# Seven block products in place of eight for the upward products of two MLPs

## The edit

Two neighbouring blocks of hidden rows form a pair. The weights of a pair (256 rows x 512 features) are seen as a 2 x 2 matrix of quarters, and the tokens (512 features x 2 sequences) as another one. Where eight products of quarters were summed, seven are now formed (Strassen's scheme in Winograd's form), from four sums of weight quarters (VectorE) and four sums of token quarters (GpSimd, once for each MLP). The sums are split into high and low parts like everything else. The results are put together from two PSUM banks: ScalarE copies three intermediate values to SBUF, and VectorE forms three of the four output blocks by additions; the fourth is left in PSUM. Pairs 2 to 7 of fc1, gate and up go this way; the first four blocks of each stay as they were. A matmul of the new scheme has 256 moving columns. The downward products are unchanged in number but are placed, in halves of two token tiles, between the seven products, at distances of two pairs (layer 0) and one pair (layer 1). In layer 1 the token values are also kept unrounded for the sums (`keep_tokens`). In lay_out the weights are reordered on the host, where one order replaces another. New buffers lie over buffers of the attention stages.

```diff
-ANGLES_AT = 7
-LAG0, LAG1 = 5, 3
+ANGLES_AT = 3
+FAST0, FAST1 = 2, 2
+LAG0, LAG1 = 6, 2
+SUMS = 4
+QUARTER = 2 * P
...
+WIDE_STAGES = (ATTENTION0, MLP0, MLP1)
...
+SUMMED = [n for n, (key, at, _) in enumerate(STREAM) if key in ("fc1", "gate", "up") and at // PIECE >= (FAST0 if key == "fc1" else FAST1)]
+
+
+def hidden_column(j, k):
+
+    return j // 2 * PIECE + (k if j % 2 else CC + (k + 2) % CC) * P
...
+    def used_width(self, n):
+
+        return 3 * QUARTER if n in SUMMED else STREAM[n][2]
+
+    def make_sums(self, dve, n):
+
+        e = SUMMED.index(n)
+        raw, out = self.raw[n % RING], self.sum_raw[e % SUMS]
+        a11, a12, a22, a21 = [raw[:, i * QUARTER:(i + 1) * QUARTER] for i in range(4)]
+        s1, s2, s3, s4 = [out[:, i * QUARTER:(i + 1) * QUARTER] for i in range(4)]
+        dve.wait_ge(*self.arrival(n))
+        dve.wait_ge(*self.sum_freed[e])
+        dve.tensor_tensor(s3, a11, a21, ALU.subtract).then_inc(self.sum_step, 1)
+        dve.tensor_tensor(s1, a21, a22, ALU.add).then_inc(self.sum_step, 1)
+        dve.wait_ge(self.sum_step, 4 * e + 1)
+        dve.tensor_tensor(s2, a22, s3, ALU.subtract).then_inc(self.sum_step, 1)
+        dve.wait_ge(self.sum_step, 4 * e + 3)
+        dve.tensor_tensor(s4, a12, s2, ALU.subtract).then_inc(self.sum_step, 1)
+
+    def split_sums_high(self, act, n):
+        e = SUMMED.index(n)
+        act.wait_ge(self.sum_step, 4 * e + 4)
+        act.activation(self.sum_high[e % SUMS][:, :], self.sum_raw[e % SUMS][:, :], ACT.Copy).then_inc(self.sum_high_ready, 1)
+
+    def split_sums_low(self, dve, n):
+        e = SUMMED.index(n)
+        dve.wait_ge(self.sum_high_ready, e + 1)
+        dve.tensor_tensor(self.sum_low[e % SUMS][:, :], self.sum_raw[e % SUMS][:, :], self.sum_high[e % SUMS][:, :].bitcast(F32),
+                          ALU.subtract).then_inc(self.sum_low_ready, 1)
...
-        width = STREAM[n][2]
+        width = self.used_width(n)
         act.wait_ge(*self.arrival(n))
         act.activation(self.high[n % RING][:, 0:width], self.raw[n % RING][:, 0:width], ACT.Copy).then_inc(self.high_ready, 1)
...
     def split_low(self, dve, n):
-        width = STREAM[n][2]
+        width = self.used_width(n)
         dve.wait_ge(self.high_ready, self.splits.index(n) + 1)
+        if n in SUMMED:
+            dve.wait_ge(self.sum_step, 4 * SUMMED.index(n) + 4)
         dve.tensor_tensor(self.low[n % RING][:, 0:width], self.raw[n % RING][:, 0:width], self.high[n % RING][:, 0:width].bitcast(F32),
                           ALU.subtract).then_inc(self.low_ready, 1)
...
-USES += [(kind, j) for j in range(HALVES1, NJ) for kind in ("gate", "up")]
+USES += [(kind, j) for j in range(HALVES1, 2 * FAST1) for kind in ("gate", "up")]
+USES += [(bank, 1, q) for q in range(FAST1, NJ // 2) for bank in "PR"]
...
+                def token_sums(m, stage):
+
+                    pool.wait_ge(h32_ready[0], h32_count(stage, 1))
+                    pool.wait_ge(h32_ready[1], h32_count(stage, 1))
+                    b11, b21, b12, b22 = [h32_of(stage, b)[:, pair, :, :].rearrange("p i l -> p (i l)") for b in range(NB) for pair in range(2)]
+                    t1, t3, t2, t4 = [t_raw[:, i, :] for i in range(4)]
+                    pool.tensor_tensor(t1, b12, b11, ALU.subtract).then_inc(m.t_sum, 1)
+                    pool.tensor_tensor(t3, b22, b12, ALU.subtract).then_inc(m.t_sum, 1)
+                    pool.wait_ge(m.t_sum, 1)
+                    pool.tensor_tensor(t2, b22, t1, ALU.subtract).then_inc(m.t_sum, 1)
+                    pool.wait_ge(m.t_sum, 3)
+                    pool.tensor_tensor(t4, b21, t2, ALU.subtract).then_inc(m.t_sum, 1)
...
+                def keep_tokens(b):
+
+                    for pair in range(2):
+                        act.wait_ge(hl_ready, 4 * MLP1 + 2 * b + pair + 1)
+                        for i in range(2):
+                            c = 2 * pair + i
+                            ins = act.activation(h32_of(MLP1, b)[:, pair, i, :], bank("h", MLP1, b, pair)[:, i * L:(i + 1) * L], ACT.Copy,
+                                                 scale=mod1[:, 1, c, b:b + 1])
+                        ins.then_inc(h32_ready[pair], 1)
...
+                def high_pair(m, q):
+                    act.wait_ge(m.act_ready, 2 * q + 2)
+                    wait(act, m.down_ready, 2 * q + 2 - len(m.parts))
+                    act.activation(pair_parts(m, q)[0], act32[:, :, :], ACT.Copy).then_inc(m.uh_ready, 2)
+
+                def token_high(m, i, after):
+                    act.wait_ge(m.t_sum, after)
+                    act.activation(t_high[:, i, :], t_raw[:, i, :], ACT.Copy).then_inc(m.t_high, 1)
+
+                def keep_first(n, m, q, first, width):
+                    act.wait_ge(m.products, 7 * (q - first) + 1)
+                    act.activation(first_product[:, 0:width], bank("P", n, q)[:, 0:width], ACT.Copy).then_inc(m.snapped, 1)
+
+                def keep_middle(n, m, q, first, width):
+                    act.wait_ge(m.products, 7 * (q - first) + 3)
+                    wait(act, m.summed, 3 * (q - first))
+                    act.activation(middle_sum[:, 0:width], bank("P", n, q)[:, 0:width], ACT.Copy).then_inc(m.snapped, 1)
+
+                def keep_seventh(n, m, q, first, width):
+                    act.wait_ge(m.products, 7 * (q - first) + 4)
+                    act.activation(seventh[:, 0:width], bank("R", n, q)[:, 0:width], ACT.Copy).then_inc(m.snapped, 1)
+
+                def gelu_pair(q):
+
+                    act.wait_ge(m0.summed, 3 * (q - FAST0) + 3)
+                    act.wait_ge(m0.ul_ready, 2 * q)
+                    act.activation(act32[:, 0, :], blocks0[:, 0:2, :].rearrange("p b l -> p (b l)"), ACT.Gelu_apprx_tanh, bias=b1[:, 2 * q:2 * q + 1])
+                    act.activation(act32[:, 1, 0:L], blocks0[:, 2, :], ACT.Gelu_apprx_tanh, bias=b1[:, 2 * q + 1:2 * q + 2])
+                    act.wait_ge(m0.products, 7 * (q - FAST0) + 7)
+                    act.activation(act32[:, 1, L:2 * L], bank("P", 0, q)[:, 0:L], ACT.Gelu_apprx_tanh, bias=b1[:, 2 * q + 1:2 * q + 2])\
+                        .then_inc(m0.act_ready, 2)
+                    high_pair(m0, q)
+
+                def silu_pair(q):
+                    act.wait_ge(m1.summed, 3 * (q - FAST1) + 3)
+                    act.wait_ge(m1.act_ready, 2 * q)
+                    act.activation(gate_blocks[:, 0:3, :], blocks1[:, :, 0, :], ACT.Silu).then_inc(m1.gate_ready, 1)
+                    act.wait_ge(m1.products, 7 * (q - FAST1) + 7)
+                    act.activation(gate_blocks[:, 3, :], bank("P", 1, q)[:, 0:L], ACT.Silu).then_inc(m1.gate_ready, 1)
...
+                for q in range(FAST1, NJ // 2):
+                    keep_first(1, m1, q, FAST1, C)
+                    if q + 1 < NJ // 2:
+                        stream.split_high(act, gate_pieces[q + 1])
+                        stream.split_high(act, up_pieces[q + 1])
+                    keep_middle(1, m1, q, FAST1, C)
+                    if q + 1 < NJ // 2:
+                        stream.split_sums_high(act, gate_pieces[q + 1])
+                    keep_seventh(1, m1, q, FAST1, C)
+                    stream.split_high(act, down_pieces[q])
+                    if q + 1 < NJ // 2:
+                        stream.split_sums_high(act, up_pieces[q + 1])
+                    silu_pair(q)
+                    high_pair(m1, q)
...
-                def mlp(m, key, hidden_step, halves):
-                    summed = 0
-                    for s in range(halves, NJ):
-                        hidden_step(s)
-                        if s >= m.lag and not summed:
-
-                            pe.wait_ge(m.act_ready, halves)
-                        for j in range(summed, s - m.lag + 1):
-                            down(m, key, j).then_inc(m.down_ready, 1)
-                            summed += 1
-
-                    for b in range(NB):
-                        for j in range(NJ - m.lag, NJ):
-                            down(m, key, j, range(b * TB, (b + 1) * TB))
+                def half_down(m, key, j, part):
+                    if j == 0:
+
+                        pe.wait_ge(m.act_ready, TB * (part + 1) if m is m0 else part + 1)
+                    done = down(m, key, j, range(TB * part, TB * part + TB))
+                    if part:
+                        done.then_inc(m.down_ready, 1)
+
+                def quarter_products(out, weight, tokens_of, first, last):
+
+                    for kk in range(2):
+                        done = split_products(pe, out, [w[:, kk * P:(kk + 1) * P] for w in weight], [t[kk] for t in tokens_of],
+                                              first and kk == 0, last and kk == 1, True)
+                    return done
+
+                def feature_pair(pair, b):
+                    return [[part[:, 2 * pair + i, columns(b)] for i in range(2)] for part in (hh, hl)]
+
+                def token_sum(i):
```

(150 more changed lines are left out.)

182 lines of the change are left out of this document (142 added, 40 removed).

## The computation

```python
# layer 0: _ln(x) is normalised over the 512 features; Wfc1 is 2048 x 512, Wfc2 512 x 2048
h = _gelu_tanh((_ln(x) * (scale2 + 1.0) + shift2) @ Wfc1.T + bfc1)
x = x + (h @ Wfc2.T + bfc2) * gamma2
...
# layer 1: Wg and Wu are 2048 x 512, Wd is 512 x 2048
h = ada_rms(x, time_emb, ln2_w, ln2_tw)
mlp = jax.nn.silu(h @ Wg.T) * (h @ Wu.T) @ Wd.T
return res + mlp
```

## The kernel as it stood

| | |
|---|---|
| time, median of 3 executions | 454.72 us (452.9 to 455.84) |
| span of the profiled execution, slowest core | 452.8 us (cores: 443.9 to 452.8) |
| TensorE matmul busy | 421.4 us, 93% |
| VectorE busy | 258.5 us, 57% |
| ScalarE busy | 196.7 us, 43% |
| GpSimd busy | 97.4 us, 22% |
| chain of waits that ended last, TensorE's share | 73% |
| mean granted TensorE clock on that core | 0.970 |

### Its profile

How to read it: one execution, slowest core, us unless ns; L and a number is a source line. 1 busy time by engine, 2 the same in 40 slices (tenths; PEclk the granted TensorE clock), 3 DMA queues, 4 the chain that set the end, 5 groups by cost and what they waited for, 6 DMA issues and landing times.

```text
span 452.8 us, 6491 instructions; the slowest of 8 cores (443.9 to 452.8 us)
## 1 busy us (share of the span) xinstructions
PE 421.4 (93%) x2380; PEld 333.6 (74%) x2380; DVE 258.5 (57%) x589; ACT 196.7 (43%) x423; POOL 97.4 (22%) x93
## 2 busy tenths in 40 slices
PE   5699997987979799999999988998999999999997
PEld 4598875765658788888887865667988888888885
DVE  0569699997876584543346777746354244244222
ACT  2155276785542394644301578721543242242220
POOL 0101235698351700000001456620000000000000
PEclk9779999996999899999999898999999999999999
DMA  5999582400001632222404130012231341330002
GB/s 150 309 210 142 157 260 115 141 1 1 2 1 38 242 93 94 93 94 69 137 2 145 44 108 33 1 48 76 68 107 47 123 122 51 108 93 1 0 0 93
DMA packets 12559, 40.97 MB, mean 90 GB/s; under 512 B 2288, under 2 KB 2544, under 8 KB 11504
## 3 DMA queue, kind: packets, MB, share of 16 engines
q1 hardware_dynamic: 12528, 40.56, 30.5%
HBM read 39.50 MB, written 1.05 MB: 90 GB/s over the span
## 4 chain that ended last, share of the span: by engine, by line
PE 73%; DVE 8%; POOL 5%; issue 5%; ACT 4%; DMA 3%; SPq 1%; POOLq 0%; DVEq 0%; ACTq 0%
PE psF L151 13%; PE psF L152 13%; PE psF L153 12%; PE psS L151 8%; PE psS L152 8%; PE psS L153 8%; DMA ring_section<-WadaT 3%; POOL prob_sb L448 2%; PE psF L789 2%; PE psF L742 2%; PE psF L354 1%; POOL x_sb L460 1%; PE psF L905 1%; PE psS L894 1%; PE psF L724 1%
## 5 line engine op out<-in xcount | busy, mean ns | idle before, releaser
L131 DVE TENSOR_TENSOR ring_low<-ring_raw,ring_high 128x1024 fp32r<-128x1024 f32 (+1 forms) x53 | 67.8, 1292 | 9.6 <-ACT ring_high L126 9.6
L448 POOL TENSOR_TENSOR prob_sb<-prob_sb,rd_sb 128x512 f32<-128x512 f32 x48 | 54.6, 1161 | 44.0 <-DVE rd_sb L1201 44.0
L152 PE MATMUL psF<-hl_sb,ring_high 128*128 128x512 f32 x160 | 63.3, 395 | 0.0
L153 PE MATMUL psF<-hh_sb,ring_low 128*128 128x512 f32 x160 | 63.2, 395 | 0.0
L151 PE MATMUL psF<-hh_sb,ring_high 128*128 128x512 f32 x160 | 63.1, 394 | 0.0
L126 ACT ACTIVATE ring_high<-ring_raw 128x1024 fp32r<-128x1024 f32 (+1 forms) x53 | 54.2, 1040 | 8.4 <-DMA ring_raw<-qkvT 8.4
L151 PE MATMUL psF<-ring_high,hh_sb 128*128 128x512 f32 (+1 forms) x112 | 45.0, 402 | 1.8 <-issue 1.0
L151 PE MATMUL psS<-ring_high,uh 128*128 128x512 f32 x112 | 44.3, 396 | 0.0
L153 PE MATMUL psS<-ring_high,ul 128*128 128x512 f32 x112 | 44.3, 396 | 0.0
L152 PE MATMUL psS<-ring_low,uh 128*128 128x512 f32 x112 | 44.3, 396 | 0.0
L437 POOL TENSOR_TENSOR rstd_sb<-var_sb,minus_half_sb 128x1 f32<-128x1 f32 x16 | 10.8, 675 | 155.2 <-DVE var_sb L1061 107.4
(11 more groups left out here) (144 smaller groups left out, 769.0 us busy)
## 6 DMA issues: line engine op xcount, KB each, us to landing
ring_section<-WadaT SPq DMA_DIRECT2D x6, 1024.0 KB, 10.0
ring_raw<-fc1T SPq DMA_DIRECT2D x8, 512.0 KB, 5.8
ring_raw<-fc2T SPq DMA_DIRECT2D x8, 512.0 KB, 5.9
ring_raw<-gateT SPq DMA_DIRECT2D x8, 512.0 KB, 4.3
ring_raw<-upT SPq DMA_DIRECT2D x8, 512.0 KB, 3.6
ring_raw<-downT SPq DMA_DIRECT2D x8, 512.0 KB, 3.5
ring_raw<-qkvT SPq DMA_DIRECT2D x6, 512.0 KB, 13.9
x_sb<-x SPq DMA_DIRECT2D x4, 256.0 KB, 11.4
```

Source lines behind the costliest of these rows:

```text
L131: dve.tensor_tensor(self.low[n % RING][:, 0:width], self.raw[n % RING][:, 0:width], self.high[n % RING][:, 0:width].bitcast(F32), ALU.subt ...
L152: pe.matmul(out, stat[0], mov[1], start=False, stop=False)
L153: return pe.matmul(out, stat[1], mov[0], start=False, stop=last)
L448: pool.tensor_tensor(p, p, rd[:, h % SLOTS, :].unsqueeze(2).to_broadcast([P, TB, L]), ALU.mult).then_inc(a.even_ready, 1)
```

## A guess before measuring

The prediction took TensorE to bound both MLPs: 12.6 us saved there against 4.5 us of new waits gave -8.1 us, from 454.7 to 446.5 us, range 441.5 to 453.

## Timing with the edit

Change in run time: +0.76%.

The changed kernel takes 457.83 us (median of 8 executions), the kernel before 454.65 us beside it. The ratio is 1.0076, with a 95% interval of 1.0042 to 1.011. The forecast was 446.5 us. Some executions of either kernel ran longer, with the cores of one die at a lower clock (up to 495.92 us); the medians in us count them, the ratios do not.

What follows compares the result with a forecast made beforehand.

Steps and rivals of the forecast that it cites:

- The price of a matmul: Both MLPs: 256 columns cost half of 512, extra weight loads hidden; 0.70 us less per pair, 12.6 us over 18 pairs.
- VectorE's load in the steady steps: Layer 1 MLP: about 14 us of VectorE work per 15.4 us step, 1.5 us allowed over six steps.
- keeping the tokens ahead of that stage: Ahead of layer 1's MLP: keeping tokens costs 0.5 us.
- The entrance of layer 0: Layer 0 MLP's entrance: GpSimd's token sums and ScalarE's extra splits delay first GELUs, holding up a downward half; 1.5 us.
- The sines: ScalarE: sines with their table loads delay it once, 1 us.
- strongest way to the other side: VectorE overruns layer 1 steps by 2.5 us, layer 0's by 0.5; about 460 us; chance of over 1% slower 0.09.

## Looking back

### Why the prediction was wrong

The main cause of the outcome: at the entrance of layer 0's MLP TensorE stops for 9.7 us and then runs 22 us at a mean clock of 0.77 on the slowest core. Of the stops 4.8 us come about because GpSimd's token sums push its bias additions into the time in which VectorE prepares the first fast step (the step that forms a pair's seven products), and GpSimd holds up VectorE there (a 256-column sum took 1.49 us beside it and 0.42 us without). Another 3.4 us come about because the first fast step puts the next pair's preparation behind its own end, and 1.2 us are ScalarE's sines. With layer 0's part undone and layer 1's kept, the kernel took 445.14 us against 454.8 of the kernel before; with the whole change it took 457.83 us.

- **The price of a matmul was right.** The prediction said that halving the columns halves the cost, 0.233 to 0.117 us, with the weight loads hidden. In layer 1 the 12 pairs should save 8.4 us by that price, and layer 1's stretch, from the last matmul of its halves to the end of its downward products, fell by 7.2 us, from 123.3 to 116.1.

- **VectorE's load in the steady steps was about right, and what it costs was put too high.** VectorE was said to need about 14 of 15.4 us in layer 1 and to cost TensorE 1.5 us over six steps. It was busy for 66.17 of 80 us there (83%, or 12.7 of 15.4) and TensorE for 79.77 of 80. Layer 1 lost 1.2 us of the 8.4, of which the view of waits (who ended TensorE's idle time) shows 0.2 us as a stop on VectorE. The 0.5 us allowed for keeping the tokens ahead of that stage did not show: it took 85.1 us before and after.

- **The entrance of layer 0 was mis-sized, and this is the step that failed.** The prediction allowed 1.5 us for it, and named the right path (late GELUs that hold up a downward half); it measured 4.8 us of stops, and half clock behind them. The four token sums were priced by GpSimd's own 1.16 us each, as work of an engine that has time. Their real price is what GpSimd's queue does to VectorE once they stand in it: GpSimd worked until 167.4 us, where it had rested from 155.6 us on in the kernel before. The two engines took turns, and in the 16 us in which GpSimd worked each VectorE operation with both inputs in SBUF took 1.4 to 1.9 us, whether it had 256, 512 or 768 columns. VectorE was busy for 17.02 of 19 us there, and the GELU low parts, which gate ScalarE's next GELU and so TensorE's first downward product, came late: stops of 1.7 and 3.1 us. The proof is that the stop moves with the work. With the bias additions put off by two steps, 0.2 us of these 4.8 us was left on the slowest core, and a new stop of 4.6 us stood where the additions now met the rotary angles (4.16 us instead of 0.94). The token sums were still on GpSimd, so alone they do not make the stops; the bias additions that they pushed back do. With the token sums moved to VectorE as well, the eight halves (the first four blocks, computed for one sequence at a time) took 15.1 us instead of 18.6, and a stop of 1.2 us stood behind them. The trace of the kernel before had it to see: beside GpSimd the two 512-column low parts at 151 us took 3.31 us together, while one such operation took 0.69 us later.

```profile
151.16 3.31 DVE L1095 TENSOR_TENSOR hl_sb<-h_sb,hh_sb 128x512 fp32r<-128x512 f32 x2 [0.28 <-ACT hh_sb L532]
```

```profile
152.32 3.27 POOL L460 TENSOR_TENSOR x_sb<-x_sb,xn_sb 128x512 f32<-128x512 f32 x2
```

The Trainium skill, page "SBUF — State Buffer", section "Who interferes with whom", says that VectorE and GpSimd share a port pair which one instruction holds to its end, and that a `tensor_tensor` with both inputs in SBUF contends with GpSimd's reads; the trace agrees, with 1.49 against 0.42 us for a weight sum.

- **The order of the first step was missed.** It was read as one step like the others. In it the splits and sums of the next pair stand behind the step's last additions, where in all later steps they stand ahead. That is a stop of 3.4 us, with VectorE idle for 6.5 us just before. Moving them up removed it: the kernel took 453.32 us with GpSimd's load unchanged, against 457.83.

- **The clock was left out of the sum.** No stop is long by itself, but TensorE never stopped in this stretch of the kernel before, and now the stops cost a second time. Behind them matmuls of 512 columns started 0.42 us apart instead of 0.23, which is the lower of the clock's two levels (1.2 and 2.4 GHz), and 22 us at a granted clock of 0.77 make 5.1 us on the slowest core; on four of the eight cores the clock cost 1.7 us. The Trainium skill, page "TensorE: Matmul & The Clock Gate", section "What's actually happening", says that the half clock is the default state, which activity lifts; the trace agrees, with the half clock behind the stops and 1.00 from 192 us on.

- **The sines were sized about right** (ScalarE makes them, with table loads, ahead of a copy for which TensorE waits): 1 us allowed, a stop of 1.2 us measured, and it stayed in every run with fast steps in layer 0.

- **The "strongest way to the other side" named VectorE, but the wrong place.** It had VectorE overrun every step (460 us). The steps were never overrun unless GpSimd worked beside them; the time came out near that number by luck, by way of the entrance and the first step.

With both causes removed (first step in the later steps' order, bias work narrowed to 2 columns, which leaves that bias nearly out of the output), layer 0's stretch, from the last matmul of its halves to the end of its downward products, fell from 88.6 to 77.5 us, against 78.5 us before. So even then the 4.2 us saved in layer 0 shrink to 1.0 us. About 1.8 us of the rest are stops that remain; some 1.4 us are in no stop in the view of waits, and not in the clock, which was at its upper level there. By the starts of the matmuls on one core, 0.7 us of them lie in eight pauses too short for that view, and 0.5 us in the restarts after the three stops.

The terms of the prediction add up to 446.6 us, where it says 446.5; that decides nothing.

### What to carry to other kernels

Price work on GpSimd by what VectorE does at that time: where both read SBUF, add to each VectorE operation about what one GpSimd operation takes (here 0.9 to 1.1 us), count also the work that the new work pushes back in GpSimd's queue, and look in the trace for the same line with two durations. When a scheme adds preparation, its steady steps are the easy part; write down for the first step what each in-order queue must have done before TensorE may go on, since a stop there can be paid twice, once in itself and once in the clock behind it. And apply such a scheme first to the stage with the most steps and the quietest entrance: with layer 1 alone the kernel took 445.14 us, with both 457.83.

### What the hardware showed that was not expected

Beside GpSimd, VectorE's operations grew by nearly the same amount whatever their size. Plain lengths of 0.23 us (128 columns), 0.42 us (256), 0.69 us (512) and 0.96 us (768) became 1.26, 1.49, 1.77 and 1.87 us: each grew by 0.9 to 1.1 us, a little less than the 1.16 us of one GpSimd operation of 512 columns, which itself grew to between 1.27 and 1.79 us. So it is the number of operations that counts: four sums of 256 columns lost 4.2 us for 1.7 us of work. If so, cutting the VectorE work beside GpSimd into fewer, larger operations should help; that was not tried.
